# Moving work about in the opening of a fused two-layer transformer kernel

## The edit

- The four operations on each FFN weight chunk are split: subtraction and mask stay in the opening and in step 0; the two scalings follow in steps 3, 5, 6 and 7 of group 0. The mask is now applied ahead of the scalings.
- The counter that the output weight waits for is set to the end of the masking. The store of the finished weight to memory moves behind the loop over the groups.
- The cosine and sine products of item 5 (second half of the keys) and their sum move ahead of group 0.
- The last values block moves from the opening into step 0 of group 0, behind the first scores.
- ScalarE computes an exponential of four columns, whose result is not used, ahead of group 0.

```diff
--- before.py
+++ after.py
@@ -223,6 +223,7 @@
             KEY_ITEMS = (0, 5)
             FILLS = NB // 2
             FILL_OF_STEP = {0: 0, 1: 1, 2: 2, 4: 3}
+            SCALED_IN = {3: (0,), 5: (1,), 6: (2,), 7: (3,)}
 
             def steps(g):
 
@@ -245,6 +246,14 @@
             def fills(g, odd):
 
                 return not odd and (not isinstance(g, int) or 0 < g < KVH)
+
+            def opened(g, item):
+
+                return isinstance(g, int) and g == 0 and item == SECOND_KEYS
+
+            def late_values(g, step):
+
+                return isinstance(g, int) and g == 0 and step == 0
 
             def place_of(item):
 
@@ -306,8 +315,6 @@
                     sp.dma_start(wmask_raw[:, :, :], a["wmask"]).then_inc(f_words, 16)
                     load_out(0)
                     load_keys(1)
-                    sp.wait_ge(f_deq, 4 * KC)
-                    sp.dma_start(w_parked, loaded[:, :, :]).then_inc(f_small, 16)
 
                     with sp.Fori(1, KVH - 2, 2) as g:
                         load_queries(g)
@@ -318,6 +325,8 @@
                         load_values(g + 2)
                         load_out(g + 1)
                         load_keys(g + 2)
+                    sp.wait_ge(f_deq, 4 * KC)
+                    sp.dma_start(w_parked, loaded[:, :, :]).then_inc(f_small, 16)
                     load_queries(KVH - 1)
                     load_out(KVH - 1)
                     sp.wait_ge(f_small, 16 * 4)
@@ -342,7 +351,7 @@
 
                     def out_weights(g):
                         if isinstance(g, int) and g == 0:
-                            pool.wait_ge(f_deq, 4 * KC)
+                            pool.wait_ge(f_deq, 2 * KC)
                         for h in range(GR):
                             wait(pool, wo_hi_s, g, GR, h + 1)
                             nc.gpsimd.tensor_tensor(wo_lo[:, h, :], raw_big[:, h * E:(h + 1) * E],
@@ -365,17 +374,21 @@
                         nc.gpsimd.tensor_tensor(probs[:, u % 2, :, :], probs[:, u % 2, :, :],
                                                 invtotal[:, u % UNITS, :].unsqueeze(2).broadcast_to([P, GR, S]), ALU.mult).then_inc(probs_done, 1)
 
-                    def dequantise(c):
+                    def masked_words(c):
 
                         wide = loaded[:, c, :].rearrange("p (g n) -> p g n", g=NG)
                         nc.gpsimd.tensor_tensor(wide, wide, zeros[:, c, :].unsqueeze(2).broadcast_to([P, NG, GROUP]), ALU.subtract).then_inc(f_deq, 1)
-                        pool.wait_ge(f_deq, 4 * c + 1)
-                        nc.gpsimd.tensor_tensor(wide, wide, scales[:, c, :].unsqueeze(2).broadcast_to([P, NG, GROUP]), ALU.mult).then_inc(f_deq, 1)
-                        pool.wait_ge(f_deq, 4 * c + 2)
-                        nc.gpsimd.tensor_tensor(loaded[:, c, :], loaded[:, c, :], scale2[:, c:c + 1].broadcast_to([P, E]), ALU.mult).then_inc(f_deq, 1)
-                        pool.wait_ge(f_deq, 4 * c + 3)
+                        pool.wait_ge(f_deq, 2 * c + 1)
                         pool.wait_ge(f_float, 2)
                         nc.gpsimd.tensor_tensor(loaded[:, c, :], loaded[:, c, :], wmask_float[:, c, :], ALU.mult).then_inc(f_deq, 1)
+
+                    def scaled_words(c):
+
+                        wide = loaded[:, c, :].rearrange("p (g n) -> p g n", g=NG)
+                        pool.wait_ge(f_deq, 2 * KC + 2 * c)
+                        nc.gpsimd.tensor_tensor(wide, wide, scales[:, c, :].unsqueeze(2).broadcast_to([P, NG, GROUP]), ALU.mult).then_inc(f_deq, 1)
+                        pool.wait_ge(f_deq, 2 * KC + 2 * c + 1)
+                        nc.gpsimd.tensor_tensor(loaded[:, c, :], loaded[:, c, :], scale2[:, c:c + 1].broadcast_to([P, E]), ALU.mult).then_inc(f_deq, 1)
 
                     def group(g, odd):
                         for step, u, items, _, _, _ in steps(g):
@@ -385,11 +398,16 @@
                             if u is not None and not items:
                                 normalise(g, u)
                             for item in items:
-                                item_sum(g, item)
+                                if not opened(g, item):
+                                    item_sum(g, item)
                                 if item == items[0]:
                                     normalise(g, u)
-                            if isinstance(g, int) and g == 0 and step < 2:
-                                dequantise(2 + step)
+                            if isinstance(g, int) and g == 0:
+                                if step == 0:
+                                    masked_words(3)
+                                if step in SCALED_IN:
+                                    for c in SCALED_IN[step]:
+                                        scaled_words(c)
                             if step == 2 and u is not None:
                                 out_weights(g)
                             if step == 1 and more(g):
@@ -418,8 +436,11 @@
                         if item == 2:
                             pool.wait_ge(f_small, 16 * 3)
                             pool.wait_ge(f_float, 1)
-                            dequantise(0)
-                    dequantise(1)
+                            masked_words(0)
+                        if item == 3:
+                            masked_words(1)
+                    masked_words(2)
+                    item_sum(0, SECOND_KEYS)
                     group(0, False)
                     with pool.Fori(1, KVH - 2, 2) as g:
                         group(g, True)
@@ -491,6 +512,8 @@
                             if last_of(g) and step > 0:
                                 norm_upper(act, 1, 2 * step - 2)
                                 norm_upper(act, 1, 2 * step - 1)
+                            if late_values(g, step):
+                                values_upper(g, 3)
                             if step in FILL_OF_STEP and fills(g, odd):
                                 values_upper(g, FILL_OF_STEP[step])
                             if turn is not None:
@@ -550,7 +573,7 @@
                     act.wait_ge(f_words, 32)
                     nc.scalar.activation(loaded[:, :, :], loaded[:, :, :].bitcast(I32), ACT.Copy).then_inc(f_float, 1)
                     nc.scalar.activation(wmask_float[:, :, :], wmask_raw[:, :, :], ACT.Copy).then_inc(f_float, 1)
-                    values_upper(0, 3)
+                    nc.scalar.activation(invtotal[:, 0, :], gates[:, :], ACT.Exp)
                     act.wait_ge(ctx_lo, KC)
                     group(0, False)
                     with act.Fori(1, KVH - 2, 2) as g:
@@ -611,13 +634,16 @@
                             if u is not None:
                                 keep_scores(g, u)
                             for item in items[:1]:
-                                item_products(g, item)
+                                if not opened(g, item):
+                                    item_products(g, item)
                             if u is not None:
                                 invert(g, u)
                             for item in items[1:]:
                                 item_products(g, item)
                             if attend is not None and items:
                                 out_rest(g, attend)
+                            if late_values(g, step):
+                                values_rest(g, 3)
                             if step in FILL_OF_STEP and fills(g, odd):
                                 values_rest(g, FILL_OF_STEP[step])
                             if out_unit is not None:
@@ -679,9 +705,9 @@
                     item_products(0, 3)
                     dve.wait_ge(in_mask, 16)
                     nc.vector.tensor_scalar(closed_key[:, :, :], mask_raw[:, :, :], 0.0, None, ALU.is_equal)
-                    values_rest(0, 3)
                     item_products(0, 4)
                     dve.wait_ge(rot_kept, 4)
+                    item_products(0, SECOND_KEYS)
                     group(0, False)
                     with dve.Fori(1, KVH - 2, 2) as g:
                         group(g, True)
@@ -761,8 +787,10 @@
                             if u is not None:
                                 score(g, u)
                             for item in items:
-                                if not (isinstance(g, int) and g == 0 and item == SECOND_KEYS):
+                                if not opened(g, item):
                                     project(g, item)
+                            if late_values(g, step):
+                                make_values(g, 3)
                             if step in FILL_OF_STEP and fills(g, odd):
                                 make_values(g, FILL_OF_STEP[step])
                             if att is not None and items:
@@ -808,7 +836,6 @@
                     turn_rotary(1)
                     make_values(0, 2)
                     project(0, 3)
-                    make_values(0, 3)
                     project(0, 4)
```

## The program it belongs to

```python
x = x + tanh(g_xattn[0]) * attention0(layernorm(x), ctx, ctx, pos, mask)
x = x + tanh(g_ffn[0]) * ffn0(layernorm(x))
...
# attention0, H = 32, KVH = 8, D = 128
q, k, v = query @ Wq, key @ Wk, value @ Wv
q = q * cos + rotate_half(q) * sin
k = k * cos + rotate_half(k) * sin
scores = where(mask == 0, -1e9, q @ k.T / sqrt(D))
out = (softmax(scores) @ v) @ Wo
...
# ffn0
W = (W_q.reshape(K, G, 64) - zeros[:, :, None]) * scales[:, :, None]
W = W.reshape(K, N) * scale2
W = W * mask
out = einsum('bsn,kn->bsk', x, W) + bias
```

## Where the time went without the edit

| what | value |
|---|---|
| median of the runs | 917.05 us |
| span of the profiled execution | 912.7 us |
| TensorE busy | 840.6 us (92%) |
| VectorE / ScalarE / GpSimd busy | 656.2 / 397.0 / 427.1 us |
| TensorE busy, 60 to 65 us | 1.66 of 5 us, granted clock 0.90 |
| TensorE busy, 65 to 70 us | 4.95 of 5 us, granted clock 0.76 |
| TensorE busy, 80 to 85 us | 4.79 of 5 us, granted clock 0.66 |
| TensorE busy, 130 to 230 us | 100.00 of 100 us, granted clock 1.00 |

### One profiled run, no edit

The page is one execution under the profiler, slowest core; times in us unless marked ns, Lnnn a source line. Parts: engine busy times, 40 slices in busy tenths (PEclk is TensorE's granted clock), DMA queues, the critical chain, the costliest instruction groups (busy, mean ns, idle before and its releaser), DMA issues. The chain is left out here.

```text
span 912.7 us, 13118 instructions
## 1 busy us (share of the span) xinstructions
PE 840.6 (92%) x4337; PEld 702.5 (77%) x4337; DVE 656.2 (72%) x1300; ACT 397.0 (43%) x1009; POOL 427.1 (47%) x386
## 2 busy tenths in 40 slices
PE   5878999999999999999999999977989999989990
PEld 4766888888888888888888888866878687777870
DVE  3776888766778876778876688774473557999975
ACT  4634334333424424325333433434124446878970
POOL 5488447535436634635733643512020048876730
PEclk9999999999999999999999999998999969999995
DMA  8302101101101100200300120006100556999817
GB/s 333 155 1 93 70 1 59 59 1 47 70 1 46 69 0 0 77 39 0 115 0 0 46 92 1 1 1 239 55 1 12 205 211 223 356 333 342 324 38 277
DMA packets 23641, 91.13 MB, mean 100 GB/s; under 512 B 6576, under 2 KB 7088, under 8 KB 15776
## 3 DMA queue, kind: packets, MB, share of 16 engines
q1 hardware_dynamic: 17440, 81.00, 24.1%
q0 software_dynamic: 6144, 9.46, 2.9%
HBM read 86.23 MB, written 14.68 MB: 111 GB/s over the span
## 5 line engine op out<-in xcount | busy, mean ns | idle before, releaser
L361 POOL TENSOR_TENSOR qT<-straight,turned 128x512 f32<-128x512 f32 x64 | 82.5, 1290 | 147.5 <-DVE turned L572 147.5
L458 ACT ACTIVATE probs<-bank,negmax 128x128 f32<-128x128 f32 x256 | 90.5, 365 | 130.3 <-DVE negmax L583 130.2
L572 DVE TENSOR_TENSOR turned<-bank,sinT 64x512 f32<-64x512 f32 x160 | 110.2, 688 | 2.2
L134 PE MATMUL bank<-wo_hi,oT_hi 128*128 128x512 f32 x256 | 101.3, 396 | 8.0 <-DVE oT_lo L596 6.2
L134 PE MATMUL bank<-xT_hi,wq_hi 128*128 128x512 f32 x256 | 105.7, 413 | 1.1 <-POOL wq_lo L340 1.1
L135 PE MATMUL bank<-xT_lo,wq_hi 128*128 128x512 f32 x256 | 101.5, 397 | 0.0
L136 PE MATMUL bank<-xT_hi,wq_lo 128*128 128x512 f32 x256 | 101.3, 396 | 0.0
L135 PE MATMUL bank<-wo_lo,oT_hi 128*128 128x512 f32 x256 | 100.6, 393 | 0.0
L136 PE MATMUL bank<-wo_hi,oT_lo 128*128 128x512 f32 x256 | 100.6, 393 | 0.0
L465 ACT ACTIVATE pT_hi<-bank 128x512 fp32r<-128x512 f32 x64 | 38.3, 598 | 133.1 <-PE bank L738 133.1
L570 DVE TENSOR_TENSOR straight<-bank,cosT 128x512 f32<-128x512 f32 x80 | 55.3, 691 | 48.2 <-PE bank L136 43.7
(11 more groups left out here) (228 smaller groups left out, 2101.3 us busy)
## 6 DMA issues: line engine op xcount, KB each, us to landing
ring<-in_ew SPq DMA_DIRECT2D x28, 1024.0 KB, 8.5
raw_big<-in_wq SPq DMA_DIRECT2D x8, 1024.0 KB, 4.8
raw_big<-in_wo SPq DMA_DIRECT2D x8, 1024.0 KB, 4.8
early_w<-in_ew SPq DMA_DIRECT2D x8, 1024.0 KB, 8.1
ring<-picked SPq DMA_DIRECT2D x8, 512.0 KB, 7.3
raw_k<-in_wk SPq DMA_DIRECT2D x8, 256.0 KB, 5.0
ctx_raw<-in_ctxT SPq DMA_DIRECT2D x4, 512.0 KB, 5.9
raw_v<-in_wv SPq DMA_DIRECT2D x8, 256.0 KB, 4.8
```

What stands on the lines that cost most here:

```text
L134: nc.tensor.matmul(out_, hi, r_hi, start=start, stop=False)
L361: nc.gpsimd.tensor_tensor(dst, straight[:, k, :], turned[:, k, :], ALU.add).then_inc(rope_sum, 1)
L458: ex = nc.scalar.activation(probs[:, u % 2, h, :], bank_scores[u % 2][:, h * S:(h + 1) * S], ACT.Exp, bias=negmax[:, u % UNITS, h:h + 1], ...
L572: last = nc.vector.tensor_tensor(turned[dst, k, :], bank[src, :], sinT[src, tok], ALU.mult)
```

## Timing with the edit

New time over old: 0.9954, so close to no change.

| what | before | changed |
|---|---|---|
| median of ten runs | 917.3 us | 912.44 us |
| lowest to highest | 914.13 to 923.63 us | 910.26 to 915.7 us |
| span of the profiled execution | 912.7 us | 912.9 us |

The ratio is 0.9954, 95% interval 0.9937 to 0.9972: 4.2 us (2.6 to 5.8) faster, about half of what was forecast. (The ratio is worked out from all the runs; the two medians by themselves differ by 4.9 us.) The two spans are equal although the changed kernel gained in its opening: the profiled execution of before was 3.5 us shorter than the changed one's in the last part, which the change doesn't touch, and 1.3 us in the middle.

A forecast was written before the change was run, and what follows sets the result against it. TensorE was taken to bound the kernel (92% of the span), waiting for GpSimd in the opening up to about 87 us. Releasing the fifth score unit 8.2 us earlier, clock effects of a microsecond either way, gave 909 us, range 906 to 912.5.

The forecast's parts named there:

- GpSimd's row of work holds back the fifth score unit, and the scalings come out of it.: Opening: eight GpSimd scalings leave the front of the sum releasing the fifth score unit, which ends at 78.4 instead of 86.6.
- The other parts bring their share.: Opening: 1.28 us table load and 2.1 us of VectorE products leave the chain; 2.8 us values block fills TensorE idle time.
- The first scores start after a wait of 2.2 us.: Ahead of the first scores: TensorE waits about 2.2 us, 1.3 more than before; fourth query item's sum ends at 52.9.
- A longer first wait may cost a microsecond of clock, fewer low stretches later may give one.: TensorE's clock: a further dip behind the longer first wait may cost a microsecond, fewer dips later may give one.
- The gain behind the fifth unit stays.: Behind the fifth score unit's sum: TensorE was without gaps there, so the 8.2 us gain should stay.
- The first transpose would no longer wait, the table load would leave the chain.: Scores to probabilities: 1.28 us load leaves; normalised probabilities ready at 58.9 instead of 63.3, TensorE still busy; earlier wait 3.86 us.
- The late scalings and the late store are free.: Later steps: eight scalings, 9 us in all, fit GpSimd idle stretches of over 5 us; store has hundreds of microseconds left.

## Review

### Why the prediction was half right

The prediction was 909 us, 8 us faster. Measured were 4.2 us (2.6 to 5.8). The main cause of the gain is GpSimd's shorter row of work: with GpSimd's weight operations regrouped and the store moved as in the change, and nothing else changed, the stretch from the sum of query item 2 to the key sum in step 4 fell from 48.96 to 44.62 us, and the kernel took 0.9965 of before's time (0.9947 to 0.9984). The main cause of the missing half is TensorE at half clock (granted clock 0.50, 1.2 of 2.4 GHz) behind two waits that the change lengthened. With useless matmuls in both waits the stretch fell from the changed kernel's 44.44 to 41.45 us, 3.0 us; with only the second wait filled it was 42.93, so each is worth about 1.5 us. That is read from the stretch, in one execution of each variant and two of the changed kernel; the kernel's whole time with both waits filled, 0.9938 (0.9906 to 0.997) of before's, is not clear of the changed kernel's 0.9954 (0.9937 to 0.9972).

The sum by the traces: 8.2 us were forecast. With both waits filled 7.5 came, so 0.7 us went into a longer chain ahead of the first scores, and the low clock took 3.0 more, which leaves the 4.5 us of the changed kernel.

- *GpSimd's row of work holds back the fifth score unit, and the scalings come out of it.* (The fifth score unit is the fifth of group 0's attention units that TensorE scores.) Right. Moved alone they freed it 4.3 us earlier, though only four of the eight counted then. In that run the second keys' sum started no sooner after item 2's (16.08 us, before 16.03), as it waited for VectorE; GpSimd's row from there on lost six operations, 6.7 us (four scalings, and a subtraction and a mask that moved ahead of it), and got 2.3 us of idle time back, behind a wait of TensorE of 3.88 us and a low stretch.
- *The other parts bring their share.* Right in sign for the stretch. All parts but the scalings made it 2.6 us shorter, which is GpSimd's idle time ahead of two sums, 1.79 and 0.79 us. With the scalings' 4.3 that makes 6.9 us, where all together and no low clock brought 7.5 to 7.6. With the low clock nearly nothing was left of this share: the stretch of the full change, 44.44 us, is only 0.2 us shorter than with the scalings moved alone, 44.62. The kernel's whole time with these parts did not fall, though (1.0004 of before's, 0.9978 to 1.0031), and why is open.
- *The first scores start after a wait of 2.2 us.* Too short: 2.69 us in the trace. GpSimd reached the first mask product before ScalarE had converted the mask and idled 0.75 us, and item 4's sum ended at 53.6 us instead of 52.9.
- *A longer first wait may cost a microsecond of clock, fewer low stretches later may give one.* This is the step that failed: a net of zero was put where 3.0 us were lost. The kernel before had two low stretches as well, at 64.0 and 81.1 us. But GpSimd was busy without a gap from 59.9 to 86.6 us and released the fifth unit at its own pace, so TensorE's slow matmuls hid behind it and removing them gave nothing: with all parts of the change but the scalings, one of the two low stretches was gone, and the release came earlier by no more than the 2.6 us of idle time taken out. The changed kernel had two again, and now TensorE's pace counted: behind the wait for the first score unit, which the values block's move had lengthened from 0.83 to 2.69 us, and behind the wait for the fifth, grown from 1.45 to 2.07 us.
- *The gain behind the fifth unit stays.* It did not at once. The release was forecast 8.2 us earlier and came 6.1 earlier, after the later start (0.7 us) and the first low stretch (1.5). The key sum of step 4 came only 4.5 earlier, and the difference is the second low stretch. From there it stayed: the loop took 510.1 to 510.5 us in all eight executions.
- *The first transpose would no longer wait, the table load would leave the chain.* Right: the wait of 3.86 us is gone, and the load of 1.28 us is done at 48.2 us. The normalised probabilities were ready at 60.7 us, not at 58.9 as forecast, and still 2 us before TensorE came for them at 62.7. What the dummy exponential brought is open, as it was not run by itself. Through TensorE's wait it brought nothing, the 2 us being more than the load. But VectorE had waited 1.64 us for the same exponentials, and from there to the products of item 7, whose sum GpSimd waited 1.99 us for, it idled only 0.54 us; so an estimate from these rows is 1.28 - 0.54, about 0.7 us.
- *The late scalings and the late store are free.* Right as far as the traces show: GpSimd still idled 3.12 us between the scalings of step 5 and its next sum, and the loop over the groups, with the store now ahead of the last group's loads, took 510.2 and 510.5 us in two executions, against 510.2 before.

Outside the stretch, both executions of the changed kernel had another low stretch at 602 to 607 us and took 1.3 us longer there than the kernel before. It is behind a wait of 1.8 us that the change doesn't touch. Whether it belongs to the changed kernel is open: of three executions of variants with filled waits one had it, and the executions of before, of the scalings alone and of all but the scalings did not.

### What to carry to other kernels

When work is taken out of the engine that sets the pace, price the next engine at the rate that it will really have: slow matmuls that hid behind the old bound come onto the path with the new one. Moving a block of matmuls out of a place where TensorE was busy opens a wait there; count what the clock may do behind it too, here 1.5 us for each of two waits of 2.7 and 2.07 us. And add up idle time on the bounding engine ahead of each of its operations: that is what reordering alone can give. Try the parts of a change one by one: here the scalings alone made the stretch as short, within 0.2 us, as all five parts together, until the waits that the other parts had opened were filled.

### What the runs showed of the hardware

Useless matmuls, put where TensorE waited, made the kernel's opening 3 us faster. A wait of 2.07 us was followed by half clock in the changed kernel (2.05 us when run again), and a wait of 2.07 us at the same place was not, in the kernel with the first wait filled. Waits of 1.78, 1.81, 1.57 and 1.54 us elsewhere kept the full clock, while 1.59 us before and 1.60 us in the kernel without the scalings' move did not. One wait near 600 us stands in all eight executions at 1.77 to 1.81 us, and half clock followed it in three of them. So the length of one wait does not decide it. All three waits of 2.69 us, ahead of the first score unit, were followed by half clock.

The Trainium skill, page "TensorE: Matmul & The Clock Gate", section "What's actually happening", says that the gate follows how busy the engine was, and that its timing runs free of the kernel's, so that the transition shifts from run to run. The mixed outcomes of equal waits agree with that; the two executions of the changed kernel gave the same stretch within 0.12 us (44.44 and 44.56).
